# Two of four down-projection blocks in the second expert stage computed as three f32r products of split operands

**Trace summary.** How to read it: one execution, slowest core, us unless ns; L and a number is a source line. 1 busy time by engine, 2 the same in 40 slices (tenths; PEclk the granted TensorE clock), 3 DMA queues, 4 the chain that set the end, 5 groups by cost and what they waited for, 6 DMA issues and landing times.

```text
span 1293.2 us, 20096 instructions
## 1 busy us (share of the span) xinstructions
PE 1089.7 (84%) x6480; PEld 953.2 (74%) x6481; DVE 822.6 (64%) x1799; ACT 560.8 (43%) x911; POOL 418.7 (32%) x341
## 2 busy tenths in 40 slices
PE   5669997499999936895699997499989995888998
PEld 4548997388888835895477775489978984778886
DVE  7875565588888857775666664745554676554443
ACT  1123333177777724661465653433342343443110
POOL 2041331256777614523133332022302333061011
PEclk9969998599999976895799999799999997889999
DMA  8402833734444450607011112422114212041000
GB/s 303 161 12 94 328 110 94 252 110 134 128 132 134 133 163 20 260 7 244 25 47 43 49 41 68 140 68 87 35 65 171 73 35 102 1 123 32 25 33 29
DMA packets 63385, 132.94 MB, mean 103 GB/s; under 512 B 9638, under 2 KB 40508, under 8 KB 62548
## 3 DMA queue, kind: packets, MB, share of 16 engines
q1 hardware_dynamic: 47444, 90.49, 20.6%
q0 software_dynamic: 13024, 38.66, 9.9%
q10 hardware_dynamic: 2848, 2.88, 0.6%
HBM read 110.18 MB, written 21.83 MB: 102 GB/s over the span
## 4 chain that ended last, share of the span: by engine, by line
PE 60%; issue 17%; DVE 10%; DMA 5%; POOL 4%; ACT 2%; SPq 1%; POOLq 0%; DVEq 0%; ACTq 0%
PE psum L573 14%; PE psum L575 13%; PE psum L574 13%; PE psum L1553 7%; PE psum L752 3%; POOL probs L1070 3%; PE psum L1536 3%; PE psum L1177 2%; DVE normed L597 1%; PE psum L1514 1%; DMA x_rows<-normed 1%; PE psum L1529 1%; PE psum L1467 1%; POOL sorted_rows L2440 1%; PE psum L624 1%
## 5 line engine op out<-in xcount | busy, mean ns | idle before, releaser
L1070 POOL TENSOR_TENSOR probs<-probs,adj_rows 128x1354 f32<-128x1354 f32 x33 | 96.0, 2909 | 253.6 <-ACT probs L833 253.6
L970 DVE TENSOR_TENSOR pt_lo<-psum,pt_hi 128x512 fp32r<-128x512 f32 x132 | 81.0, 640 | 140.3 <-ACT pt_hi L863 140.2
L1778 DVE TENSOR_TENSOR w_up_lo<-expert_w,w_up_hi 128x1024 fp32r<-128x1024 f32 x116 | 140.3, 1225 | 42.1 <-ACT w_up_hi L1606 34.6
L573 PE MATMUL psum<-values_hi,pt_hi 128*128 128x256 f32 x484 | 141.9, 293 | 14.1 <-DVE pt_lo L970 14.0
L863 ACT CAST pt_hi<-psum 128x512 fp32r<-128x512 f32 x132 | 68.1, 551 | 183.3 <-PE psum L752 177.4
L1606 ACT CAST w_up_hi<-expert_w 128x1024 fp32r x116 | 121.4, 1048 | 47.0 <-DVE target_row L1768 27.0
L575 PE MATMUL psum<-values_hi,pt_lo 128*128 128x256 f32 x484 | 137.1, 283 | 0.0
L574 PE MATMUL psum<-values_lo,pt_hi 128*128 128x256 f32 x484 | 136.6, 282 | 0.0
L1553 PE MATMUL psum<-expert_w,ht_rest 128*128 x464 | 109.8, 379 | 0.8 <-ACT ht_rest L1637 0.8
L1886 POOL DMA_INDIRECT y_rows<-slot_y,target_row x58 | 57.3, 988 | 161.7 <-DVE slot_y L1817 113.7
L573 PE MATMUL psum<-w_up_hi,xt_hi 128*128 128x512 f32 x232 | 104.1, 449 | 0.8 <-issue 0.5
(11 more groups left out here) (409 smaller groups left out, 2939.4 us busy)
## 6 DMA issues: line engine op xcount, KB each, us to landing
adj_rows<-in_adj SPq DMA_DIRECT2D x30, 677.0 KB, 4.8
expert_w<-in_L_ffn_W SPq DMA_DIRECT2D x16, 1024.0 KB, 11.0
expert_w<-in_L_ffn_Wgu SPq DMA_DIRECT2D x8, 1024.0 KB, 9.1
adj_t_rows<-in_adj_t SPq DMA_DIRECT2D x10, 677.0 KB, 8.3
gathered<-y_rows SPq DMA_DIRECT2D x8, 512.0 KB, 5.7
expert_w<-in_L_ffn_Wd SPq DMA_DIRECT2D x8, 512.0 KB, 11.4
routed_raw<-in_f_routed_out SPq DMA_DIRECT2D x4, 1024.0 KB, 9.5
mask_dram<-mask_bias SPq DMA_DIRECT2D x10, 338.5 KB, 5.8
```

The costliest lines, as they stand in the source:

```text
L573: eng.matmul(o, lhs[0], rhs[0], start=start, stop=False)
L970: v.tensor_tensor(pt_lo[:, n_ % NPT, 0:w_ * P], psum[:, turn_bank(x, n_), 0:w_ * P], pt_hi[:, n_ % NPT, 0:w_ * P].bitcast(F32), ALU.subtra ...
L1070: ins = p.tensor_tensor(probs[:, r % NPROB, 0:N], probs[:, r % NPROB, 0:N], adj_rows[:, r % NADJ, :], ALU.mult)
L1778: v.tensor_tensor(up_lo_of[x][parity][:, :, cols], up_w[:, e, :, cols].rearrange("p o k n -> p (o k) n"), up_hi_of[x][parity][:, :, cols]. ...
```

**Old kernel.**

| What | Before |
|---|---|
| median of three runs | 1292.91 us |
| profiled execution, its own time | 1294.92 us |
| its span in the trace | 1293.2 us |
| busy over the span: TensorE, VectorE, ScalarE | 84%, 64%, 43% |
| second expert stage, 650 to 790 us (140.00 us): TensorE busy | 139.28 us, granted clock 1.00 |
| the same: VectorE, ScalarE, GpSimd busy | 91.72, 82.93, 46.02 us |
| f32 down blocks (L1553), both stages | x464 passes, two to a block |
| `down_hi`, four blocks, ScalarE, first expert stage (L1630) | 1047 ns each |
| `down_lo`, four blocks, VectorE, first expert stage (L1802) | 1226 ns each |
| `xt_lo`, 128x256 difference from PSUM, VectorE (L1783) | 425 ns each |

**Task.**

```python
logits = xf @ Wg
topw, topi = jax.lax.top_k(logits, TOP_K)          # 2 of 8 experts
topw = jax.nn.softmax(topw, axis=-1)
...
gu = jnp.einsum('nd,edh->enh', xf, Wgu) + bgu[:, None, :]   # 256 -> 2 x 512
g, u = jnp.split(gu, 2, axis=-1)
h = jax.nn.silu(g) * u                                      # the inner rows, 512 wide
eo = jnp.einsum('enh,ehd->end', h, Wd) + bd[:, None, :]     # down: 512 -> 256
out = jnp.einsum('end,ne->nd', eo, comb)
```

**Patch.** In `L2_ffn` the down weights' and the turned inner rows' first two blocks are split into `hi` and `lo` parts, and their products are done by `product`; the other two blocks stay f32. The turned inner rows, formerly four blocks in one PSUM bank (3), go to two banks (3 and 4), two blocks in each, and ScalarE copies each bank for itself. `L1_ffn` does what it did.

```diff
-        SPLIT_DOWN = {"L1_ffn": True, "L2_ffn": False}
+        SPLIT_DOWN = {"L1_ffn": 4, "L2_ffn": 2}
...
             def turn_h(k):
-                for c in range(NH_):
-                    pe.wait_ge(s.h_kept, begun["h_kept"] + k * NH_ + c + 1)
-                    for j in range(4):
-                        ins = pe.transpose(psum[:, 3 + c, j * P:(j + 1) * P], slot_h[:, (4 * c + j) * P:(4 * c + j + 1) * P],
-                                           ident[:])
+                for c in range(2):
+                    if c < NH_:
+                        pe.wait_ge(s.h_kept, begun["h_kept"] + k * NH_ + c + 1)
+                    for j in range(split):
+                        b = c * split + j
+                        ins = pe.transpose(psum[:, 3 + c, j * P:(j + 1) * P], slot_h[:, b * P:(b + 1) * P], ident[:])
                     ins.then_inc(s.h_turned, 1)
...
                 pe.wait_ge(s.ht_kept, begun["ht_kept"] + k + 1)
-                if split:
-                    pe.wait_ge(s.ht_lo, begun["ht_lo"] + k + 1)
-                    pe.wait_ge(s.down_lo, begun["down_lo"] + k + 1)
+                pe.wait_ge(s.ht_lo, begun["ht_lo"] + k + 1)
+                pe.wait_ge(s.down_lo, begun["down_lo"] + k + 1)
...
-                a.copy(down_hi[:], down[x][:, e, 0:4, :].rearrange("p o b n -> p (o b) n")).then_inc(s.down_hi, 1)
+                a.copy(down_hi[:, 0:split, :], down[x][:, e, 0:split, :].rearrange("p o b n -> p (o b) n")).then_inc(s.down_hi, 1)
 
             def keep_h(k):
-                if split:
-                    a.wait_ge(s.h_turned, begun["h_turned"] + k * NH_ + 1)
-                    a.copy(ht_hi[:], psum[:, 3, :]).then_inc(s.ht_hi, 1)
-                a.wait_ge(s.h_turned, begun["h_turned"] + (k + 1) * NH_)
-                a.copy(ht_rest[:], psum[:, 2 + NH_, :]).then_inc(s.ht_kept, 1)
+                cols = slice(0, split * P)
+                a.wait_ge(s.h_turned, begun["h_turned"] + 2 * k + 1)
+                a.copy(ht_hi[:, cols], psum[:, 3, cols]).then_inc(s.ht_hi, 1)
+                a.wait_ge(s.h_turned, begun["h_turned"] + 2 * k + 2)
+                a.copy(ht_rest[:, cols], psum[:, 4, cols]).then_inc(s.ht_kept, 1)
...
                     active(k, 1)
-                    split_down(k, first)
+                split_down(k, first)
                 keep_h(k)
...
-                v.tensor_tensor(down_lo[:], down[x][:, e, 0:4, :].rearrange("p o b n -> p (o b) n"),
-                                down_hi[:].bitcast(F32), ALU.subtract).then_inc(s.down_lo, 1)
+                v.tensor_tensor(down_lo[:, 0:split, :], down[x][:, e, 0:split, :].rearrange("p o b n -> p (o b) n"),
+                                down_hi[:, 0:split, :].bitcast(F32), ALU.subtract).then_inc(s.down_lo, 1)
...
-                v.tensor_tensor(ht_lo[:], psum[:, 3, :], ht_hi[:].bitcast(F32), ALU.subtract).then_inc(s.ht_lo, 1)
+                cols = slice(0, split * P)
+                v.tensor_tensor(ht_lo[:, cols], psum[:, 3, cols], ht_hi[:, cols].bitcast(F32), ALU.subtract).then_inc(s.ht_lo, 1)
...
-                if split:
-                    split_down(k)
-                    keep_h(k)
+                split_down(k)
+                keep_h(k)
```

More of the change, by code:

```diff
@@ L1499, in moe_tensor @@
             HB, NH_ = 8 if x == "L1_ffn" else 4, H_CHUNKS_OF[x]
-            split = 4 if SPLIT_DOWN[x] else 0
+            split = SPLIT_DOWN[x]
             pe.wait_ge(s.placed, begun["placed"] + 1)
```

**Estimate beforehand.** The prediction took TensorE to bound the second expert stage: 0.14 us saved a slot over 29 slots gives 4.2 us, less 0.6 us in the last slot, so 3.6 us off, 1289.3 us, range 1287.6 to 1291.4.

**Outcome.** Change in run time: +0.41%.

The kernel became slower: 1296.91 us (median of 20 runs, 1289.21 to 1301.9) against 1290.88 us for the kernel before (20 runs, 1285.71 to 1295.06). The ratio is 1.0041, 95% interval 1.0027 to 1.0056. The profiled execution took 1295.86 us, its span is 1294.1 us.

What follows compares the result with a forecast made beforehand.

Steps and rivals of the forecast that it cites:

- so the pace stays TensorE's: Second expert stage: TensorE, with a down product every 5.86 us, was to keep setting the pace after the change.
- VectorE's sum of busy time: Second expert stage: VectorE's 3.8 us busy a slot were to become 4.9, under TensorE's 5.7.
- VectorE's gating with the turn of the gated rows: Second expert stage: gated rows come at 708.44 us, their turn starts near 709.54, so the added VectorE work fits.
- the forecast's 1.1: Second expert stage: slack of some 1.1 us between the gated rows' arrival and the start of their turn.
- 0.2 was forecast: Second expert stage: of the gated rows' slack of some 1.1 us, 0.2 us was expected to go.
- TensorE's term: Down product, second expert stage: a block costs 0.36 instead of 0.43 us, saving 0.14 us a slot, 4.2 over 29 slots.
- The last slot's longer chain: Last slot, turn to down product: one more difference and one more copy with nothing to hide behind, about 0.6 us.
- The counter-case named: Second expert stage: VectorE's added work delays gated rows, stalling 0.3 us in each of 29 slots, about 1297.5 us; slower: 0.06.

**Why the prediction was wrong.**

- **The main cause.** GpSimd issues the fetch of a slot's rows behind the store of an earlier slot's result, in one queue, and the change made this fetch come too late. The subtraction that VectorE gained (the low part of the down weights) holds up every second store, which then takes 1.36 us and not 0.99, and TensorE asks for the rows sooner; the rows landed too late and TensorE waited. With only GpSimd's order altered, so that the fetch goes ahead by one slot, the changed kernel took 1284.73 us, 0.36% under the kernel before (1289.36) by these medians and 0.62% by the ratio over all runs, where the change as it was is 0.41% over it by that ratio; the same edit on the kernel before gave 1289.61 us, no difference that the timing could tell. With VectorE's new subtraction left out for all slots but the first, the changed kernel took 1289.4 us, level with before.
- **The forecast was 3.6 us faster (1289.3 us, range 1287.6 to 1291.4); measured is 0.41% slower by the ratio (1296.91 against 1290.88 us).** The step that failed is "so the pace stays TensorE's". It compared VectorE's sum of busy time with TensorE's, and VectorE's gating with the turn of the gated rows. Both held: VectorE was busy for 113.81 of 140 us, and the gated rows came 0.79 us before their turn (707.00 to 707.79), where it was 0.94 before (708.44 to 709.38 in the timeline; the forecast's 1.1 took the turn from the chain of waits): 0.15 went, 0.2 was forecast. But a sum of busy time says nothing of a loop through several engines and queues. The result copy, which VectorE makes in the same fixed order, was never followed to its user, and neither the store nor the fetch behind it had a term in the sum. They set the pace: 5.87 us a slot, and not the 5.68 that TensorE needs when the rows are there.
- **How small the room was.** Before, a fetch was issued at 705.94 us; fetches in that stretch took 2.7 to 3.1 us to land, and 0.89 us lie between a landing and the start of the up product where TensorE waits for it. That sums to 709.5 to 709.9, and TensorE began that product at 710.20 in the chain of waits: room of 0.3 to 0.7 us. (Near the end of the stage, where fetches took 3.6 us to land, there was none: two slots took 6.36 and 6.30 us.) After the change TensorE comes round sooner, as its down product is 0.14 us shorter, and the copy does not: in both kernels it starts 1.8 to 2.0 us after the gating, and the added subtractions come behind it. (Measured from the start of the last down matmul, the copy therefore starts after 0.61 to 0.69 us and not 0.46 to 0.55.) And every second store takes 0.37 us more. The two together, 0.51 us, are about the room.
- **The store's extra time** comes from VectorE's new subtraction of the down weights. A store that GpSimd began at 703.26 us, after that subtraction had begun (703.06, 0.69 us long), took 1.36 us; one that began at 708.99, just ahead of it (709.05), took 0.99. In the changed kernel 15 stores and one fetch began 0.10 to 0.36 us into a VectorE subtraction of two SBUF tiles, and each took longer by what was left of the subtraction, less 0.11 to 0.13 us; no other did. With the subtraction left out all stores took 0.97 to 1.00 us. The Trainium skill, page "SBUF — State Buffer", section "Who interferes with whom", states: "A DVE instruction with two SBUF inputs contends with a GpSimd instruction that reads SBUF". The trace agrees: the subtraction reads two SBUF tiles, the store's issue reads its list of target rows, and the issue took 0.37 us more.
- **TensorE's term was nearly right, and was not the one that counted.** Six f32r products took 0.72 us for two f32 blocks of 0.86, the 0.14 us that was forecast. With rows always on time in both, a slot fell from 5.77 us (the kernel before with the fetch moved) to 5.68 (the changed kernel with the fetch moved), 0.09 and not 0.14. The last slot's longer chain was right: the last two result copies are 3.96 us apart (796.93 to 800.89) where they were 3.31 (797.05 to 800.36), 0.65 us more; 0.6 was forecast.
- **The sum.** The stage grew by 4.1 us, from 179.1 to 183.2. Against the kernel with the fetch moved (174.5 us) the late rows cost 8.8 us: 25 slots at 5.87 and not 5.68 us are 4.8 (2.1 of it in two slots of 6.85 and 6.65 us near the end, where a fetch takes 3.6 us or more to land), and one early slot of 9.07 us, where that kernel took 5.26 (640.23 to 645.49), gives 3.8. The medians differ by 6.0 us; the traces are of one execution each, and they assign 4.1 of them.
- **The counter-case named was 1297.5 us, by gated rows that come too late.** The time came out so, the mechanism did not, so the nearness is luck: the gated rows kept 0.79 us of slack, and it was the fetched rows that were late.
- **Open.** Leaving out the subtraction brought the stage from 183.2 to 177.0 us, 6.2 of the 8.8 us, with the copy where it was; this takes away the hold on the store, but also 0.69 us of VectorE's work a slot. That the remaining 2.5 us come from TensorE's earlier return, for which the fetch behind the store has no room, is likely but was not tested. That the early slot of 9.07 us comes in every execution is not shown: it is read from one trace.

**What to carry to other kernels.**

When work is added to an engine that has idle time, follow each thing that this engine hands on to its last user, prefetches included: a fetch queued behind a store inherits everything that delays the store. Before trusting a slack, write down the loop (result copy, store, fetch, landing, first use) and compare its length with the slot's, not the engines' sums. A prefetch whose buffer is free should not stand behind an unrelated store in one queue: moved ahead it changed nothing that the timing could tell in the kernel before (0.9991), and turned this change from a loss (ratio 1.0041) into a gain (0.9938).

**What the runs showed of the hardware.**

- A VectorE subtraction of two SBUF operands, once begun, holds up GpSimd's issue of an indirect DMA: 0.99 us become 1.36 (and a fetch 0.97 become 1.97 us, at 637.56 us, when it met a subtraction of 1.23 us that had begun at 637.46). A subtraction with one operand in PSUM did not: with the new subtraction left out, 12 stores began with 0.34 to 0.36 us of such a one still to run, and took 0.99 us.
- A wait for rows costs TensorE more than the wait. From landing to the next up product went 0.89 us, 0.41 of them behind the turn with no release that the profile shows. In its instruction order TensorE reads the expert's number there, a read that takes 302 ns (median of L1504). It began at 767.6 us, behind the late turn (767.45), and at 702.0 us, ahead of a turn that was on time (702.42). That this read is what the 0.41 us are is argued, not tested.
- Two idle gaps of TensorE, 1.31 and 0.45 us between 640 and 643 us, were followed by a granted clock of 0.53 over the next 3 us, with matmuls of 0.43 us where they took 0.23.
